# Narrow attentions: the plan without doubled score steps, masks behind scores and maxima, the ring's whole-array entry in the middle of a step

### What is the reference?

```python
def attention_a(x, ...):                   # b is alike, with one more score term
    q, k, v = split(x @ in_proj_w.T + in_proj_b)          # 16 heads of 8
    scores = einsum('bqhd,bkhd->bhqk', q, k) * 8 ** -0.5
    scores = where(j > i, -inf, scores)                   # causal
    return softmax(scores) @ v, then the output projection
def attention_b(x, ...):
    scores = q @ k.T / sqrt(8) + lambda * (tanh(q) @ J) @ tanh(k).T
    ...
```

### Which lines change?

The plan puts at most one score step in a slot. In a slot the mask matmuls of the scores and then those of the maxima come after both the scores and the maxima of that half. The whole-array entry moves from the end of the slot to the middle of its first half, between the masks and the context, and with it its place in the ring, between the maxima of lanes 2, 3 and those of lanes 0, 1; VectorE and ScalarE take it at the matching places of the same slot.

```diff
@@ -401,14 +401,11 @@
             if all(done(x_at, name, s - 2) for name in needs[u]):
                 m_now.append(m_next)
                 m_next += 1
-        for extra in range(2):
-            if s_next < len(s_steps) and (extra == 0 or s % EXTRA_EVERY == 0 and s_now and m_next < len(m_steps)):
-                u, t = s_steps[s_next]
-                if extra and t == 0:
-                    break
-                if done(x_at, ("turn", u), s - 2) and done(x_at, ("v", t // CH), s - 1):
-                    s_now.append(s_next)
-                    s_next += 1
+        if s_next < len(s_steps):
+            u, t = s_steps[s_next]
+            if done(x_at, ("turn", u), s - 2) and done(x_at, ("v", t // CH), s - 1):
+                s_now.append(s_next)
+                s_next += 1
         u = after["turn"]
         if x_now is None and u < len(units) and done(m_at, last_m[u], s - 2):
             x_now, after["turn"] = ("turn", u), u + 1
@@ -438,7 +435,6 @@
     return units, m_steps, s_steps, last_m, last_s, slots
 
 
-EXTRA_EVERY = 6
 LANE_ORDER = (2, 3, 0, 1)
 
 
@@ -465,9 +461,10 @@
     RING, RINGB, PRING, CTXB = 3, 4, 3, 7
     ring = []
     for m_now, s_now, x_now in slots:
-        ring += [("m", n, l) for n in m_now for l in LANE_ORDER]
+        ring += [("m", n, l) for n in m_now for l in LANE_ORDER[0:2]]
         if x_now is not None:
             ring.append(x_now)
+        ring += [("m", n, l) for n in m_now for l in LANE_ORDER[2:4]]
     number = {name: e for e, name in enumerate(ring)}
 
     def by_act(name):
@@ -647,13 +644,19 @@
                             mm = nc.tensor.matmul(out[:, i, 0:m], kt[rows(l), b, keys], qt[rows(l), b, queries],
                                                   start=(x == 0), stop=(not masked and x == len(operands) - 1),
                                                   tile_position=(LANE * l, 0))
-                    if masked:
+                    if not masked:
+                        mm.then_inc(scored.sem, 1)
+
+                def mask_score(n, p):
+
+                    u, j, c, t, q0, m = s_piece(n)
+                    if t >= CH * c:
                         for i in range(2):
-                            mm = nc.tensor.matmul(out[:, i, 0:P], w["identb"][:, :], w["mask_kq"][:, :], start=False,
-                                                  stop=True)
-                    mm.then_inc(scored.sem, 1)
-
-                def maxima(n, l):
+                            mm = nc.tensor.matmul(pair(n, p)[:, i, 0:P], w["identb"][:, :], w["mask_kq"][:, :],
+                                                  start=False, stop=True)
+                        mm.then_inc(scored.sem, 1)
+
+                def one_maximum(n, l):
 
                     u, j, c, tile, kc, m = m_piece(n)
                     out, b = entry(("m", n, l)), j % 2
@@ -668,19 +671,18 @@
                     if not masked:
                         mm.then_inc(given.sem, 1)
 
-                def mask_maxima(n, l):
+                def maxima(n, lanes):
+
+                    for l in lanes:
+                        one_maximum(n, l)
+
+                def mask_maxima(n, lanes):
 
                     u, j, c, tile, kc, m = m_piece(n)
                     if kc == c:
-                        nc.tensor.matmul(bank(("m", n, l))[:, m - P:m], w["identb"][:, :], w["mask_qk"][:, :],
-                                         start=False, stop=True).then_inc(given.sem, 1)
-
-                def two_maxima(n, lanes):
-
-                    for l in lanes:
-                        maxima(n, l)
-                    for l in lanes:
-                        mask_maxima(n, l)
+                        for l in lanes:
+                            nc.tensor.matmul(bank(("m", n, l))[:, m - P:m], w["identb"][:, :], w["mask_qk"][:, :],
+                                             start=False, stop=True).then_inc(given.sem, 1)
 
                 def apply(n, half):
 
@@ -764,26 +766,28 @@
                 pe.wait_ge(ready.sem, ready.base + 3)
                 for s, (m_now, s_now, x_now) in enumerate(slots):
                     behind = slots[s - 1][1] if s else []
-                    for n in s_now[0:1]:
+                    for n in s_now:
                         score(n, 0)
                     for n in m_now:
-                        two_maxima(n, LANE_ORDER[0:2])
-                    for n in behind[0:1]:
+                        maxima(n, LANE_ORDER[0:2])
+                    for n in s_now:
+                        mask_score(n, 0)
+                    for n in m_now:
+                        mask_maxima(n, LANE_ORDER[0:2])
+                    if x_now is not None:
+                        feed(x_now)
+                    for n in behind:
                         apply(n, 0)
-                    for n in s_now[0:1]:
+                    for n in s_now:
                         score(n, 1)
                     for n in m_now:
-                        two_maxima(n, LANE_ORDER[2:4])
-                    for n in behind[0:1]:
+                        maxima(n, LANE_ORDER[2:4])
+                    for n in s_now:
+                        mask_score(n, 1)
+                    for n in m_now:
+                        mask_maxima(n, LANE_ORDER[2:4])
+                    for n in behind:
                         apply(n, 1)
-                    for n in behind[1:]:
-                        apply(n, 0)
-                        apply(n, 1)
-                    for n in s_now[1:]:
-                        score(n, 0)
-                        score(n, 1)
-                    if x_now is not None:
-                        feed(x_now)
 
             @block.scalar
             def _(act):
@@ -830,9 +834,10 @@
                             take_context(s_steps[n][0])
                     for n in s_now:
                         exp(n, 0)
-                        exp(n, 1)
                     if x_now is not None and by_act(x_now):
                         take(x_now)
+                    for n in s_now:
+                        exp(n, 1)
 
             @block.vector
             def _(dve):
@@ -911,10 +916,12 @@
                     spread_blocks(join["q"], slice(1, 4, 2), w["b_j"][:, :], by_lam[:, 0:1])
                     spread_blocks(join["k"], slice(1, 4, 2), w["ident"][:, :], scale["k"])
                 for s, (m_now, s_now, x_now) in enumerate(slots):
-                    if s and slots[s - 1][2] is not None and not by_act(slots[s - 1][2]):
-                        take(slots[s - 1][2])
                     for n in m_now:
-                        take_maxima(n, LANE_ORDER)
+                        take_maxima(n, LANE_ORDER[0:2])
+                    if x_now is not None and not by_act(x_now):
+                        take(x_now)
+                    for n in m_now:
+                        take_maxima(n, LANE_ORDER[2:4])
                         if n == last_m[m_steps[n][0]]:
                             join_maxima(m_steps[n][0])
     repped.passed(n_rep)
```

### What did one profiled run look like?

How to read it: one execution, slowest core, us unless ns; L and a number is a source line. 1 busy time by engine, 2 the same in 40 slices (tenths; PEclk the granted TensorE clock), 3 DMA queues, 4 the chain that set the end, 5 groups by cost and what they waited for, 6 DMA issues and landing times. The chain is left out here.

```text
span 3638.5 us, 47666 instructions
## 1 busy us (share of the span) xinstructions
PE 3342.3 (92%) x18432; PEld 1156.8 (32%) x18432; DVE 2416.7 (66%) x3623; ACT 2071.8 (57%) x2719; POOL 1479.5 (41%) x1018
## 2 busy tenths in 40 slices
PE   6999999899999998788888787999999999999997
PEld 3333333433333334111111153333333333333324
DVE  3677782357656724799999955766666666666635
ACT  2457565334654653799999842545554555545553
POOL 2544410121212000000000002888888888888891
PEclk7789887878988888555555586999999999999998
DMA  2000000000000000221111001000000001000000
GB/s 96 24 24 24 13 1 1 1 1 1 1 1 1 2 1 35 20 20 14 18 15 14 6 1 29 15 15 15 15 15 15 15 15 30 15 15 15 15 1 12
DMA packets 52515, 53.68 MB, mean 15 GB/s; under 512 B 41473, under 2 KB 42625, under 8 KB 51778
## 3 DMA queue, kind: packets, MB, share of 16 engines
q1 hardware_dynamic: 49698, 41.18, 6.0%
q0 software_dynamic: 2592, 9.44, 0.8%
HBM read 25.44 MB, written 4.19 MB: 8 GB/s over the span
## 5 line engine op out<-in xcount | busy, mean ns | idle before, releaser
L1747 POOL TENSOR_TENSOR wi_acc<-wi_acc,wi_pr 128x1024 f32<-128x1024 f32 x448 | 1053.3, 2351 | 148.6 <-ACT wi_pr L1941 100.9
L844 DVE TENSOR_REDUCE na_pmax<-ps 128x1 f32<-128x512 f32 (+3 forms) x1280 | 706.4, 604 | 337.2 <-PE ps L665 173.4
L1941 ACT ACTIVATE wi_pr<-ps,d_undo 128x1024 f32<-128x1024 f32 x512 | 561.9, 1112 | 591.1 <-PE ps L1777 556.9
L1996 DVE TENSOR_REDUCE wi_pmax<-ps 128x1 f32<-128x512 f32 x1024 | 658.9, 686 | 352.6 <-PE ps L1819 345.3
L802 ACT ACTIVATE na_pr<-ps,n_undo 128x1024 f32<-128x1024 f32 (+3 forms) x640 | 617.0, 985 | 376.3 <-PE ps L647 204.7
L1205 PE MATMUL ps<-di_qs,di_ks 72*128 72x512 bf16 x1024 | 528.8, 620 | 84.6 <-ACT ps L1233 28.2
L1216 DVE TENSOR_REDUCE di_m_head<-ps 128x1 f32<-128x1024 f32 x512 | 580.6, 1212 | 14.1 <-PE ps L1205 14.1
L1233 ACT ACTIVATE ps<-ps,di_m_head 128x1024 f32<-128x1024 f32 x512 | 557.1, 1091 | 21.6 <-DVE di_m_head L1216 21.5
L1791 PE MATMUL ps<-wi_pr,wi_v 128*64 128x512 f32 x2048 | 494.5, 604 | 1.2 <-ACT wi_pr L1941 1.2
L701 PE MATMUL ps<-na_pr,na_vs 128*32 128x256 f32 (+1 forms) x4608 | 375.3, 412 | 9.5 <-ACT na_us L794 8.4
L1774 PE MATMUL ps<-wi_qq,wi_kk 128*128 128x512 f16 x1024 | 310.1, 385 | 6.6 <-ACT wi_pr L1941 5.7
(11 more groups left out here) (342 smaller groups left out, 3419.7 us busy)
## 6 DMA issues: line engine op xcount, KB each, us to landing
wi_qq<-wi_high SPq DMA_DIRECT2D x32, 256.0 KB, 4.3
bf_tu<-f_up POOLq DMA_DIRECT2D x9, 512.0 KB, 4.8
bf_td<-f_down POOLq DMA_DIRECT2D x9, 512.0 KB, 5.5
di_qs<-dq_parts SPq DMA_DIRECT2D x144, 32.0 KB
di_ks<-dk_parts SPq DMA_DIRECT2D x144, 32.0 KB
wi_kh<-wi_high SPq DMA_DIRECT2D x16, 256.0 KB, 3.1
wi_kk<-wi_high SPq DMA_DIRECT2D x16, 256.0 KB, 4.8
wi_kk<-wi_low SPq DMA_DIRECT2D x16, 256.0 KB, 4.6
```

What stands on the lines that cost most here:

```text
L844: nc.vector.tensor_reduce(pmax[:, u % 2, l, tile - CH * c, kc:kc + 1], bank(("m", n, l))[:, 0:m], AX.X, ALU.max).then_inc(took_v.sem, 1)
L1747: nc.gpsimd.tensor_tensor(part, so_far, pr[:, n % RING, :], ALU.add).then_inc(summed.sem, 2 if t == 1 else 1)
L1941: nc.scalar.activation(pr[:, n % RING, :], ps[:, slot(n):slot(n) + 2, :].rearrange("p a b -> p (a b)"), ACT.Exp, scale=w["d_undo"][:, inde ...
L1996: nc.vector.tensor_reduce(pmax[:, 2 * j + n:2 * j + n + 1], bank(e + n), AX.X, ALU.max).then_inc(took_v.sem, 1)
```

### What were the times without the change?

| | before |
|---|---|
| time, median of 3 runs | 3659.22 us (3647.75 to 3662.94) |
| profiled execution, its own time | 3640.34 us |
| its span | 3638.5 us |
| mean granted TensorE clock of the span | 0.831 of full |
| TensorE busy | 3342.3 us (92%) |
| VectorE busy | 2416.7 us (66%) |
| ScalarE busy | 2071.8 us (57%) |
| exponentials of the narrow attentions (line 802), ScalarE | x640, 617.0 us busy, 376.3 us idle before them |
| maxima of the narrow attentions (line 844), VectorE | x1280, 706.4 us busy, 337.2 us idle before them |

### What was expected?

Both narrow attentions were taken as bound in turns by TensorE, issuing in program order, and VectorE, reading four maxima banks per step. 3659 - 24 (masks) - 6 (doubled steps) = 3629, taken as 3632 us; range 3598 to 3668.

### Did it help?

Change in run time: -3.6%.

| | before | after |
|---|---|---|
| median | 3653.48 us (3634.66 to 3662.94, 4 runs) | 3524.24 us (3510.39 to 3528.92, 4 runs) |
| profiled execution, its own time | 3640.34 us | 3528.92 us |
| its span | 3638.5 us | 3527.1 us |
| mean granted TensorE clock of the span | 0.831 | 0.842 |

The ratio is 0.9638 (95% interval 0.9597 to 0.9679): 3.6% faster, about 132 us of 3653. The forecast was 3632 us, 3598 to 3668.

What follows compares the result with a forecast made beforehand.

Steps and rivals of the forecast that it cites:

- doubled score steps: Second score steps in a slot, both narrow attentions: removing 14 an attention saves 14 us, less 11 us tail; 6 us for both.
- over VectorE's time: In doubled slots: each of 14 doubled steps an attention costs 1 us beyond what VectorE needs, 14 us taken away.
- a longer tail: End of each attention: 4 more steps at 2.7 us, where 15 exponentials fill 20 us; 11 us lost.
- doubling mostly buys scoreless slots later: Narrow attentions: much of the second score step only buys later steps without a score, as scores wait for maxima and turn.
- The masks: Masked steps of both attentions: 0.54 us gained in 22 of 64 steps each, 12 us an attention, 24 us for both.
- there the gain is hidden: Masked steps with full maxima: VectorE needs 4 x 684 ns = 2.74 us, what the step already takes, so no gain.
- the forecast's 0.54 us: Gain of a masked step bound by TensorE: halves fall from 1.37 to 1.10 us, 0.27 us each, 0.54 us a step.
- The entry in the middle: Whole-array entry in the slot's first half: replaces one matmul form change by another; no term, except a few us in masked steps.
- The rival: Doubled steps cost nothing in VectorE's shadow; tail grows 12 steps an attention, 65 us: 3700 us at most, 3680; slower 0.13.

### Why was the prediction wrong?

The forecast said faster, with a sum of 30 us; it was faster by about 132 us. The direction was right and both parts did bring time, but both sizes were far too small, and the time lay outside the range.

**The main cause is the doubled score steps.** With them alone taken out the kernel was 107 us faster (ratio 0.9708). The forecast took 14 of them at 1 us over VectorE's time in each attention, less 11 us for a longer tail, net 6 us for both. This is the term that failed most:
- There are 19 and 20 of them, which the plan would have shown if counted.
- A doubled slot and the one behind it take 1.94 us in attention a and 3.14 us in b over two plain slots, not 1 us: 100 us together. "Over VectorE's time" is the wrong step: it took VectorE to set the pace, so that part of the second step's matmuls would cost nothing. But in two plain slots TensorE is busy for 5.81 of 5.97 us in a and 6.46 of 6.59 us in b, VectorE for 4.66 us. TensorE's added work is in the time nearly in full: 1.38 us a pair in a and 2.89 us in b, where a score takes two matmuls a lane and the forecast counted both attentions alike. That is 84 of the 100 us.
- The sum also left ScalarE out. Three score steps in two slots are six exponentials of 1.11 us; in one such pair of attention a they took 6.22 us in a run, against 4.8 us that VectorE needs for two full maxima steps. TensorE, in program order, waited 0.71 us for an exponential with the next maxima behind it, and VectorE stood idle for 1.22 and 0.60 us. TensorE waited so in 16 of the 19 pairs of a and in 12 of the 20 of b, 17 us in all. In the other 8 pairs of b it was busy for 11.69 of 11.76 us, and they make 41 of b's 63 us. They ran at half clock for 46% of their time; how much of the 41 us comes of that was not isolated, but three pairs of b that ran at full clock throughout, with an entry in both slots, took 11.10 us where two plain slots with two entries at full clock take 8.04 us.
- The tail grew by 1.8 us in all, not 22 us, with the doubled steps alone taken out; with the full change by 19 us. The plan is only 3 slots longer in each attention: the steps that had been doubled went into slots that had maxima and no scores, 71 before and 38 after, and slots of that kind took no longer with scores in them (3.20 and 3.65 us without; with scores, in the kernel without doubled steps, 2.99 and 3.29 us). The sentence that doubling mostly buys scoreless slots later was right.

On the exponentials, the Trainium skill's page "ScalarE: Activation LUTs", section "What ACT_TABLE_LOAD costs", says that back-to-back activations overlap by about 93 ns. This case's trace agrees: six that last 1.11 us each ended within 6.22 us, which is 1.02 us from start to start, 0.09 us of overlap.

**The masks: 24 us forecast, 74 us measured alone (ratio 0.9797).** The step that failed is "a full maxima step needs 4 x 684 ns = 2.74 us of VectorE, just what the masked step already takes; there the gain is hidden". 684 ns is how long one reduction lasts, not how often one can start. Fed in time, reductions start 0.60 us apart (median 598 ns over 611 neighbours of full width in the kernel before), so VectorE's floor is 2.40 us a step. A masked step of 2 x 1.37 = 2.74 us had 0.34 us to give even at full width. A masked slot gained 0.55 us on average, much the forecast's 0.54 us; but that is the mean over all 69 masked slots that are plain, not doubled or behind a doubled one, where the forecast let 22 in each attention count. They gave 38 us, and the doubled pairs another 22 us: 60 us in the profiled runs, which lie 58 us apart.

That scores and maxima on different lanes start together unless a whole-array matmul stands between was right: with the masks grouped, and with no mask between, they start within 0.01 us. The Trainium skill's page "TensorEngine Tiling (Array Packing)", section "Key Properties", says that a change of tiling mode drains the engine. The trace is in line with it: before, with a mask between, the maxima started 0.54 us after the scores (232.29 to 232.83 us), and a half slot of 1.37 us took 1.11 us with the masks grouped. The 0.54 us hold the mask's own matmuls too, so they are no measure of a drain.

**The entry in the middle: no term forecast.** Alone it cost 0.35% (0.07 to 0.63%), about 13 us, and the kernel with the other two parts and the entry left last measured 3501.74 us against 3524.24 us. So the change's gain is despite this part. Why it costs was not isolated; with the entry in the middle the stretches with maxima spent more time at half clock, 426 us instead of 355 us where it moved alone, and 242 us instead of 194 us in the full change.

The parts overlap. Alone they come to 107 + 74 - 13 = 168 us, together they brought 132 us. Once the doubled steps are gone, grouping the masks brings some 43 us instead of 74.

**The rival,** doubled steps in VectorE's shadow and a tail 12 steps longer in each attention, 3680 to 3700 us, is refuted: with the doubled steps alone taken out the kernel was 107 us faster and the two tails 1.8 us longer. Its sum did not add up either: 65 us less the whole 24 us of the masks is already 3700 us, and with that gain kept in part the time would be longer, not 3680 us.

What stays open: how much of the gain came through a higher granted clock. With the doubled steps alone taken out, the time at half clock in the stretches with maxima fell from 355 to 231 us. Filling the scoreless slots of the kernel before with matmuls brought it down to 303 us and gained nothing (3664.94 us, ratio 1.0047), but those matmuls cost time of their own, so that run does not part the two. What the clock gave where TensorE sets the pace was not tested. Nor was the split of a doubled pair's cost between TensorE and ScalarE: it is read from the trace, where TensorE's busy time is partly modelled, and no run changed one of them alone.

### What carries over to other kernels?

Before a burst is placed in a pipelined slot, add up every engine for the slot and the next one, and ask which of them has room in a plain slot: here TensorE had next to none (busy for 5.81 of 5.97 us), so nearly all of the burst's matmuls went into the time; and the third pair of exponentials filled ScalarE, whose wait reached VectorE because TensorE issues in order. Take an engine's floor from the spacing of its instructions in a stretch where it is surely fed, never from the mean duration: a run without gaps in a merged timeline can still be one that is kept waiting. Keep matmuls that share the array on different lanes next to each other, and put what uses the whole array behind all of them.

### What did the runs show of the hardware?

- VectorE reductions of 128x512 from PSUM last 684 ns and can start every 598 ns. The Trainium skill's page "VectorE: DVE Perf Modes", section "The DRAIN you can't avoid", says that the next operation does not start until the pipe is empty, and that one which is not held starts earlier; these runs show the second case, 86 ns of overlap.
- The granted clock and the time of one kernel go together: twelve runs of before, compared with the kernel with filled slots, lie between 3622.40 us at 0.836 and 3668.84 us at 0.819. Yet with scoreless slots filled the clock was 0.833 to 0.841 and the time 3664.94 us. A mean clock does not say in which slots it was low, nor what the work that raised it cost.
